# A vision-transformer layer on one core: the last lift on GpSimd, host-laid positions, and the class token's products in column groups

## The chip, the core and the metric

One core of a Trainium2 chip. The metric is device microseconds of one launch. Engines are named as in the profile: PE (TensorE), DVE (VectorE), ACT (ScalarE), POOL (GpSimd), SP (SyncE, which here issues DMAs).

## The reference

32 images of 3x64x64 are cut into 16 patches each and embedded to 256 features; a class token comes ahead, so there are 32 x 17 rows. Then one attention layer (16 heads of 64, 4 key heads, rotary positions, causal mask) and one feed-forward layer whose weights are rounded to three values and whose activations are rounded to 8 bits per row.

```python
h = _L0_tok_ref(x, L0_tok_W, L0_tok_b, L0_tok_pos_emb)      # patches @ W.T + b + pos_emb
h = jnp.concatenate([jnp.broadcast_to(cls_tok, (h.shape[0], 1, h.shape[2])), h], axis=1)
h = h + _L0_attn_ref(_layernorm(h, axis=-1), L0_attn_Wq, L0_attn_Wk, L0_attn_Wv, L0_attn_Wo)
h = h + _L0_ffn_ref(_layernorm(h, axis=-1), L0_ffn_w_gate, L0_ffn_w_up, L0_ffn_w_down)
# ffn: down(silu(gate(x)) * up(x)); each product takes round(x * 127/max|x|) and round(w/mean|w|) in -1..1
```

Because of the causal mask the class token sees only itself, and it is the same for all images: its row is computed once.

## The kernel before, in words

The 512 patch rows are four tiles of 128 rows (t = 1 to 4); the class token is tile 0 with one row. The whole program is written by hand as one list of calls per engine; each call waits on counting semaphores, and an engine runs its list strictly in order. The feed-forward goes through the tiles in the order 1, 2, 0, 3, 4 (`ORDER`, index k), so k = 2 is the class token and k = 4 (`TILES`) the last tile.

Front. SP issues the loads in one queue: six chunks of patches and embedding weight (`xw_sb`, L241), Wv and Wk, Wq, the rotary tables, the three feed-forward weights, Wo (L242 to L249). ACT's own queue carries `pw` (positions and bias), the class token in 8 copies and the unit matrix `eyef` (L1094 to L1096). PE starts with `WARM` = 8 matmuls on ones (L505), then the embedding (`embed`, L498) chunk by chunk. Behind chunk 1 a matmul with a picking matrix (L511) lays the 16 position rows plus bias out over 128 rows, and ACT copies them to `posb` (L1098). DVE adds `posb` to each embedded tile (`add_pos`, L614) and takes variances; POOL raises them to the power -1/2 (`inv_std`, L1181). POOL also clears `kb` and `vb` (L1238, L1247) and makes the low halves of the split weights (`split_lo`, L1187).

Middle. PE projects keys and queries in ten slots (`project`), DVE multiplies each by cosine and sine (`rotate`, L655), POOL adds them up (`combine`, L1197). Values go through device memory and back into `vb`. Scores per tile: DVE masks and takes the maximum, POOL subtracts it (`shift`, L1205), ACT takes exponentials (`exps`), DVE sums them (`sum_exps`, L693), POOL divides (`normalise`, L1213), PE transposes (L363), ACT copies (`copy_pT`), PE multiplies by values (`mix`, L381), ACT copies (`copy_oT`, L1006), PE applies Wo (`attend_out`, L399), DVE adds to the rows (`add_attended`, L701). For the class token `attend_out(0)` is a product of `vT` (L881, 8 equal columns) and a summed Wo. Between these ACT lifts and rounds the feed-forward weights (`lift_weights`, `round_weights`) and DVE clips them (`clip`).

Feed-forward, for each k: `norm2` on DVE (with one POOL power in it), `transpose_xq` on PE, `copy_xqT` on ACT, `gate_up` on PE, `silu` on ACT, `gate_product` on DVE, `product_scale` on DVE (row maximum L778, scale), `lift_product` on ACT (times scale plus a large constant, which rounds), `round_product` on POOL (minus the constant, to bf16, L1235), `transpose_g2` on PE, `copy_g2T` on ACT, `down` on PE (L489), `finish` on DVE (L832), store on SP (L276).

For the class token (k = 2) the 1024 features of gate and up are laid over 8 partitions of 128 columns: the row `xq_cls` stands between zeros, and for each of 8 blocks m a matmul (L426) with 8 weight columns, all zero but column m, adds the block's 128 outputs into row m. The row maximum is then spread over the partitions by a matmul with ones (`spread_largest`, L451).

The last tile has a shorter way: `last_product` on DVE, then its four quarters of 256 columns are lifted (`lift_last`), 0 and 2 by DVE, 1 and 3 by ACT (L1078), transposed as f32 (`transpose_last_g2`, L475), copied with the constant taken off (`copy_last_g2T`, DVE and ACT), and multiplied (`down(4)`). SP issues all five stores.

## Time and profile before

| what | us |
|---|---|
| runs of the kernel before (3) | 93.1, 93.82, 107.39 |
| median | 93.82 |
| the profiled execution: its own time | 93.38 |
| its span, first to last instruction | 91.4 |
| busy in the span: PE / DVE / ACT / POOL | 80.3 / 63.5 / 61.4 / 43.8 |

The span is what the trace covers; 93.38 is what the same execution took in all. The granted clock of PE was 0.993 on the mean. A row of a timeline gives start, duration from first start to last end of a merged group, engine, line, output and input names, and in brackets the idle time of the engine ahead of it with what ended it.

### The profile page before, as it was taken

The page shows a single profiled execution, that of the slowest core. Times are in us where ns is not written, and L with a number is a line of the kernel's source. Part 1 is how long each engine was busy: PE and PEld are TensorE (multiplying, and loading weights), DVE is VectorE, ACT ScalarE, POOL GpSimd, SP SyncE. Part 2 cuts the span into 40 slices and gives each one's busy share as a digit, 9 for nine tenths or more (in the row PEclk, how much of TensorE's full clock was granted, in tenths as well). Part 3 has the DMA queues.
Part 4 walks back from the last instruction along what each step waited for, and adds up shares of the span by engine and source line. Part 5 has one row for each costly group of instructions (what it writes and reads, how often), then busy time and mean ns, then how long its engine had stood idle before and what let it go on. Part 6 is the DMA issues. An engine that isn't in the chain of part 4 may idle for free.

```text
span 91.4 us, 2257 instructions
## 1 busy us (share of the span) xinstructions
PE 80.3 (88%) x850; PEld 66.2 (72%) x853; DVE 63.5 (70%) x181; ACT 61.4 (67%) x99; POOL 43.8 (48%) x60
## 2 busy tenths in 40 slices
PE   5999999999999999996999996989999886948900
PEld 5986786499999969985879883758798544436600
DVE  0021049751999999899218988989998788999910
ACT  0500482666199999797999878999992194976600
POOL 7909955789649964779603265030508031040000
PEclk9999999999999999999999999999999999999997
DMA  1899999999201104600000000000000000200152
GB/s 38 320 392 417 409 407 430 416 420 404 91 0 61 54 18 94 141 6 7 0 0 7 0 0 0 7 0 0 0 7 0 0 0 7 57 0 0 19 85 83
DMA packets 5773, 10.05 MB, mean 110 GB/s; under 512 B 2874, under 2 KB 4099, under 8 KB 5251
## 3 DMA queue, kind: packets, MB, share of 16 engines
q1 hardware_dynamic: 5554, 9.79, 29.4%
q10 hardware_dynamic: 208, 0.12, 0.6%
q8 instruction: 6, 0.10, 0.4%
q14 instruction: 5, 0.03, 0.1%
HBM read 8.83 MB, written 1.08 MB: 109 GB/s over the span
## 4 chain that ended last, share of the span: by engine, by line
DVE 36%; PE 27%; POOL 18%; issue 9%; ACT 4%; POOLq 1%; DVEq 0%
POOL qr L1197 11%; PE bank L498 8%; PE bank L505 4%; POOL rstd L1181 4%; DVE q L778 4%; PE bank L399 4%; DVE rs L655 4%; DVE g L754 3%; DVE stats L713 2%; POOL sc L1205 2%; PE bank L489 2%; DVE h_sb L832 2%; PE bank L289 2%; DVE h_sb L701 2%; PE bank L334 2%
## 5 line engine op out<-in xcount | busy, mean ns | idle before, releaser
L1181 POOL TENSOR_TENSOR rstd<-rstd,mhalf 128x1 f32<-128x1 f32 (+3 forms) x10 | 6.5, 648 | 20.1 <-DVE rstd L715 14.9
L399 PE MATMUL bank<-wo_sb,oT 128*128 128x256 f32 x64 | 14.7, 382 | 0.0
L399 PEld LDWEIGHTS bank<-wo_sb,oT 128*128 128x128 f32 x64 | 11.9, 190 | 1.8 <-DVE h_sb L701 0.2
L498 PE MATMUL bank<-xw_sb 128*128 128x256 f32 x48 | 11.3, 384 | 0.0
L498 PEld LDWEIGHTS bank<-xw_sb 128*128 128x128 f32 x48 | 8.9, 194 | 1.4 <-issue 0.3
L1197 POOL TENSOR_TENSOR qr<-rc,rs 128x256 f32<-128x256 f32 x8 | 7.4, 925 | 4.5 <-DVE rs L655 4.5
L1235 POOL TENSOR_SCALAR g2q<-rc 128x512 bf16<-128x512 f32 x6 | 3.7, 622 | 8.6 <-ACT rc L1057 8.5
L655 DVE TENSOR_TENSOR rc<-bank,tab_sb 128x512 f32<-128x512 f32 x10 | 6.7, 670 | 0.1
L655 DVE TENSOR_TENSOR rs<-bank,tab_sb 128x512 f32<-128x512 f32 x10 | 6.8, 678 | 0.0
L973 ACT COPY kb<-kr 32x544 f32<-32x544 f32 x8 | 5.3, 664 | 2.0 <-DVE kr L871 1.9
L334 PE MATMUL bank<-yT_hi,wq_hi 128*128 128x256 f32 x32 | 6.5, 284 | 0.0
L334 PE MATMUL bank<-yT_hi,wq_lo 128*128 128x256 f32 x32 | 6.4, 279 | 0.0
L334 PE MATMUL bank<-yT_lo,wq_hi 128*128 128x256 f32 x32 | 6.4, 279 | 0.0
L1197 POOL TENSOR_TENSOR qr<-rs,rc 128x256 f32<-128x256 f32 x8 | 5.9, 740 | 0.0
L1039 ACT ACTIVATE sg<-bank,q 128x512 f32<-128x512 f32 x8 | 5.4, 694 | 0.5 <-PE bank L441 0.3
L441 PE MATMUL bank<-tern_gate,xqT 128*128 128x512 bf16 x13 | 4.1, 379 | 1.8 <-ACT xqT L1022 1.4
L614 DVE TENSOR_TENSOR h_sb<-bank,posb 128x256 f32<-128x256 f32 x4 | 1.7, 422 | 5.2 <-PE bank L498 5.2
L1022 ACT ACTIVATE xqT<-bank,magic 128x256 bf16<-128x256 f32 x4 | 1.9, 467 | 4.9 <-PE bank L409 4.9
L1187 POOL TENSOR_TENSOR wq_lo<-wq_sb,wq_hi 128x512 fp32r<-128x512 f32 x4 | 5.1, 1304 | 0.1
L489 PE MATMUL bank<-tern_down,g2T 128*128 128x256 bf16 (+1 forms) x40 | 5.1, 273 | 0.0
L334 PEld LDWEIGHTS bank<-yT_hi,wq_hi 128*128 128x128 f32 x32 | 4.9, 189 | 0.0
L334 PEld LDWEIGHTS bank<-yT_lo,wq_hi 128*128 128x128 f32 x32 | 4.9, 188 | 0.0
(156 smaller groups left out, 208.8 us busy)
## 6 DMA issues: line engine op xcount, KB each, us to landing
xw_sb<-in_xw SPq DMA_DIRECT2D x6, 384.0 KB, 5.0
wq_sb<-in_wq SPq DMA_DIRECT2D x2, 512.0 KB, 8.2
raw_gate<-in_w_gate SPq DMA_DIRECT2D x1, 1024.0 KB, 10.3
raw_up<-in_w_up SPq DMA_DIRECT2D x1, 1024.0 KB, 12.2
raw_down<-in_w_down SPq DMA_DIRECT2D x1, 1024.0 KB, 14.2
wo_sb<-in_wo SPq DMA_DIRECT2D x1, 1024.0 KB, 16.3
wvk_sb<-in_wvk SPq DMA_DIRECT2D x1, 512.0 KB, 7.0
v_scratch<-v_sb SPq DMA_DIRECT2D x4, 128.0 KB
```

Of the source, the lines that this page charges most:

```text
L334: last = nc.tensor.matmul(bank[PROJ[s]][:, j * HALF:(j + 1) * HALF], w[:, c, j, :].bitcast(F32R), y[:, c, half * HALF:(half + 1) * HALF].b ...
L399: last = nc.tensor.matmul(bank[7][:, 0:C], oT[:, t % 2, k // R, k % R, :], wo_sb[:, k // R, k % R, :], start=k == 0, stop=k == 2 * R - 1)
L441: last = nc.tensor.matmul(bank[2 + 2 * half + i][0:n, :], xqT[:, k % 2, c, 0:n], tern[name][:, col:col + 512], start=c == 0, stop=c == CC - 1)
L489: last = nc.tensor.matmul(bank[DOWN_BANK[k]][0:n, 0:C], g2T[:, k % 2, c, 0:n], tern["down"][:, c * C:(c + 1) * C], start=c == 0, stop=c == ...
L498: last = nc.tensor.matmul(bank[t - 1][:, 0:C], xw_sb[:, c, tcols(t)], xw_sb[:, c, TOK:TOK + C], start=c == 0, stop=c == FC - 1)
L655: last = nc.vector.tensor_tensor(dst[:, s % 2, :, :].rearrange("p j (b n) -> p (j b) n", n=N), x, tab[:, :].unsqueeze(1).broadcast_to([P, ...
L973: last = nc.scalar.copy(kb[ps, :, bs, g * S:(g + 1) * S], kr[ps, :, :, :])
L1039: nc.scalar.activation(sg[0:n, k % 2, half * 512:(half + 1) * 512], bank[2 + 2 * half][0:n, :], ACT.Silu, scale=q1[0:n, t, 4:5]).then_inc( ...
L1181: nc.gpsimd.tensor_tensor(rstd[0:n, t, i, 1 + i:2 + 2 * i], rstd[0:n, t, i, 0:1 + i], mhalf[0:n, 0:1 + i], ALU.pow).then_inc(done, 1)
L1187: nc.gpsimd.tensor_tensor(lo.bitcast(F32R), w, hi, ALU.subtract).then_inc(w_lo_ready, 1)
L1197: last = nc.gpsimd.tensor_tensor(qr[:, j, bs, r - 1, :], left.rearrange("p (b n) -> p b n", n=N), right.rearrange("p (b n) -> p b n", n=N) ...
L1235: nc.gpsimd.tensor_scalar(g2q[0:n, k % 2, cols], g2m[0:n, cols], 1.0, -MAGIC, ALU.mult, ALU.add).then_inc(g2q_ready, 1)
```

## The change

Five things change.

1. The last quarter of the last product (`lift_last(3)`) is done by POOL; ACT keeps quarter 1. The store of the last tile is issued by ACT instead of SP.
2. The positions come from the host for all 128 rows, with the bias beside them (`pw_sb` 128 x 2 x 256), loaded by SP behind chunk 2. The matmul and ACT's copy go; POOL adds the two. `WARM` is 7.
3. The class token has 128 equal copies of its row where it had 8: one row is loaded by ACT early, 127 by SP behind Wo; `vT`, `norm2`, the maximum and the scales of the class token run over 128 partitions.
4. The class token's gate and up products go over four column groups of 32: QC = 2 blocks per group, each with 32 weight columns, to PSUM partitions 32q to 32q+31. Its transposed product goes to bank 7.
5. The lists of PE, DVE, ACT and POOL are put in another order between 40 and 82 us.

```diff
-CR = IC
+QR = 32
+QC = IC * QR // P
-WARM = 8
+WARM = 7
...
                 sp.dma_start(xw_sb[:, c, :], xw[c]).then_inc(ld_x[c], 16)
+                if c == 2:
+                    sp.dma_start(pw_sb[:, :, :], pw).then_inc(ld_pw, 16)
...
             sp.dma_start(wo_sb[:, :, :, :], wo).then_inc(ld_wo, 16)
+            sp.dma_start(h_sb[1:P, 0, :], cls_tok[1:P, :]).then_inc(ld_copies, 16)
...
-            for k, t in enumerate(ORDER):
+            for k, t in enumerate(ORDER[:-1]):
...
-                        for m in range(CR):
+                        for m in range(QC):
                             for c in range(CC):
-                                col = c * INNER + m * P
-                                last = nc.tensor.matmul(bank[2 + i][0:CR, 0:P], xq_cls[:, c, CR - 1 - m:2 * CR - 1 - m],
-                                                        tern[name][:, col:col + P],
-                                                        start=m == 0 and c == 0, stop=m == CR - 1 and c == CC - 1)
+                                for q in range(P // QR):
+                                    col = c * INNER + (q * QC + m) * P
+                                    last = nc.tensor.matmul(bank[2 + i][q * QR:(q + 1) * QR, 0:P],
+                                                            xq_cls[:, c, QR - 1 - m:2 * QR - 1 - m],
+                                                            tern[name][:, col:col + P],
+                                                            start=m == 0 and c == 0, stop=m == QC - 1 and c == CC - 1)
...
-                pe.wait_ge((lifted_by_dve, lifted_by_act)[j % 2], j // 2 + 1)
+                pe.wait_ge(*((lifted_by_dve, 1), (lifted_by_act, 1), (lifted_by_dve, 2), (lifted_by_pool, 1))[j])
...
-                if c == 1:
-                    pe.wait_ge(ld_pw, 16)
-                    nc.tensor.matmul(bank[7][:, 0:C], pw_sb[:, 0:P], pw_sb[:, P:P + C],
-                                     start=True, stop=True).then_inc(pos_psum, 1)
```

The list of PE:

```diff
+            mix(2)
             scores(3)
-            mix(2)
             scores(4)
+            transpose_xq(0, (proj_read, 9))
             attend_out(2, (h1_ready, 2))
-            transpose_xq(0, (proj_read, 9))
             transpose_probs(3, (pT_ready, 2))
             gate_up(0)
+            mix(3)
+            transpose_xq(1, (sg_ready, 1))
             transpose_probs(4, (pT_ready, 3))
-            transpose_xq(1, (sg_ready, 1))
-            mix(3)
             gate_up(1)
...
             attend_out(4, (h1_ready, 4))
+            transpose_g2(0, (pT_ready, 4))
             spread_largest(2)
             transpose_xq(3, (sg_ready, 5))
-            transpose_g2(0, (pT_ready, 4))
+            transpose_g2(1, (g2T_ready, 2))
             gate_up(3)
             down(0, (oT_ready, 8))
             transpose_xq(4, (sg_ready, 7))
-            transpose_g2(1, (g2T_ready, 2))
             gate_up(4)
+            transpose_g2(2, (h1_ready, 5))
             down(1, (oT_ready, 8))
-            transpose_g2(2, (g2T_ready, 4))
-            transpose_g2(3, (g2T_ready, 6))
+            transpose_g2(3, (g2T_ready, 4))
```

The list of DVE:

```diff
+            clip(0, 0)
             rotate(9)
-            clip(0, 0)
...
+            clip(1, 1)
             sum_exps(4)
-            clip(1, 1)
             norm2(1)
             gate_product(0)
             norm2(2)
             product_scale(0)
+            gate_product(1)
+            norm2(3)
+            product_scale(1)
+            gate_product(2)
             clip(2, 0)
-            gate_product(1)
-            product_scale(1)
+            largest_of_class(2)
             clip(2, 1)
-            norm2(3)
-            gate_product(2)
-            largest_of_class(2)
             product_scale(2)
             norm2(4)
+            gate_product(3)
             finish(0)
-            gate_product(3)
             product_scale(3)
```

The list of ACT:

```diff
-            act.dma_start(pw_sb[:, :], pw).then_inc(ld_pw, 16)
-            act.dma_start(h_sb[0:CR, 0, :], cls_tok).then_inc(ld_cls, 16)
+            act.dma_start(h_sb[0:1, 0, :], cls_tok[0:1, :]).then_inc(ld_cls, 16)
             act.dma_start(eyef[:, :], eye_f).then_inc(ld_eyef, 16)
-            act.wait_ge(pos_psum, 1)
-            nc.scalar.copy(posb[:, :], bank[7][:, 0:C]).then_inc(posb_ready, 1)
...
+            exps(2)
             copy_pT(1)
-            exps(2)
             lift_weights(0, 1)
             copy_oT(1)
+            lift_weights(1, 0)
             round_weights(0, 1)
-            lift_weights(1, 0)
-            lift_weights(1, 1)
             copy_pT(2)
             round_weights(1, 0)
+            lift_weights(1, 1)
+            copy_oT(2)
             round_weights(1, 1)
-            copy_oT(2)
-            lift_weights(2, 0)
+            copy_xqT(0)
             exps(3)
             exps(4)
+            lift_weights(2, 0)
             nc.scalar.activation(ahead[:, :], mask_sb[:, 0:1], ACT.Silu)
-            copy_xqT(0)
             copy_pT(3)
             silu(0)
+            copy_xqT(1)
+            copy_pT(4)
+            copy_oT(3)
             lift_weights(2, 1)
-            copy_xqT(1)
-            copy_oT(3)
             silu(1)
-            round_weights(2, 0)
-            copy_pT(4)
             lift_product(0)
             copy_xqT(2)
-            round_weights(2, 1)
+            round_weights(2, 0)
             copy_oT(4)
             silu(2)
+            round_weights(2, 1)
             lift_product(1)
+            copy_g2T(0)
             copy_xqT(3)
-            copy_g2T(0)
+            lift_product(2)
             silu(3)
-            lift_product(2)
...
             lift_last(1)
-            lift_last(3)
             copy_last_g2T(1)
             copy_last_g2T(3)
+            act.wait_ge(out_ready, TILES + 1)
+            act.dma_start(out[(ORDER[TILES] - 1) * TI:ORDER[TILES] * TI, 1:S, :], o_sb[:, ORDER[TILES], :])\
+                .then_inc(last_stored, 16)
```

The list of POOL:

```diff
             inv_std(0, 0, var_ready, rstd_ready, 0)
+            pool.wait_ge(ld_pw, 16)
+            nc.gpsimd.tensor_tensor(posb[:, :], pw_sb[:, 0, :], pw_sb[:, 1, :], ALU.add).then_inc(posb_ready, 1)
             nc.gpsimd.memset(vb[:, :, :], 0.0).then_inc(vb_zero, 1)
...
             shift(1)
+            normalise(1)
             shift(2)
-            normalise(1)
             combine(7)
+            normalise(2)
             combine(8)
-            normalise(2)
             combine(9)
...
             round_product(3)
+            lift_last(3)
```

POOL's `lift_last` waits for the scale and for the rounding of product 3, then does one `tensor_scalar` (times the scale, plus the constant) on its 256 columns:

```python
nc.gpsimd.tensor_scalar(g2m[:, cols], g2[:, 0, cols], q1[:, ORDER[TILES], 3:4], MAGIC,
                        ALU.mult, ALU.add).then_inc(lifted_by_pool, 1)
```

## Rows read from the trace of the kernel before

**Rows 1.** Windows: stretch, busy PE, PEld, DVE, ACT, POOL, clock, DMA share, GB/s.
```profile
62.00:68.00 6.00, 6.00 (x112) 5.16 (x110) 5.62 (x14) 5.72 (x10) 1.24 (x2) 1.00 0.01 3
```

**Rows 2.** Chain that ended last, in order of time: start, us, what.
```profile
39.89 2.84 POOL qr L1197 x4
42.73 0.62 POOL pp L1213
...
82.90 1.95 PE bank L489 x16
...
86.75 0.48 DVE h_sb L832
```

**Rows 3.** Front: SP, PEld and PE of the timeline; the chunks' landing (tile view).
```profile
0.72 2.88 SPq L241 DMA_DIRECT2D xw_sb<-in_xw  x6
1.03 3.78 PE L505 MATMUL bank<-ones 128*128 128x128 f32 x16 [1.03 <-DVE ones L842]
4.40 3.47 PEld L498 LDWEIGHTS bank<-xw_sb 128*128 128x128 f32 x16
8.20 0.69 PE L511 MATMUL bank<-pw_sb 32*128 32x256 f32 x2
8.82 1.99 PE L498 MATMUL bank<-xw_sb 128*128 128x256 f32 x8
...
DMA to landing us min/median/max: 3.5/5.0/6.2
```

**Rows 4.** Front: POOL and DVE of the timeline, up to tile 1's power.
```profile
7.05 0.55 POOL L1181 TENSOR_TENSOR rstd<-rstd,mhalf 1x1 f32<-1x1 f32 x1 [2.38 <-DVE eyeb L847]
7.56 3.50 POOL L1247 MEMSET vb<- 98x4096 f32 x1
...
11.82 1.29 POOL L1187 TENSOR_TENSOR wv_lo<-wvk_sb,wv_hi 128x512 fp32r<-128x512 f32 x1 [0.53 <-ACT wv_hi L958]
...
12.56 0.42 DVE L614 TENSOR_TENSOR h_sb<-bank,posb 128x256 f32<-128x256 f32 x1 [4.72 <-PE bank L498]
...
13.93 0.57 POOL L1181 TENSOR_TENSOR rstd<-rstd,mhalf 128x1 f32<-128x1 f32 x1 [0.82 <-DVE rstd L629]
```

**Rows 5.** Middle, timeline: combine, copy of vT, sum of exponentials, mix, copy of oT.
```profile
31.20 0.75 POOL L1197 TENSOR_TENSOR qr<-rs,rc 128x256 f32<-128x256 f32 x1
...
31.75 0.16 DVE L881 COPY vT<-bank 128x16 f32<-128x16 f32 x1
...
41.14 0.44 DVE L693 TENSOR_REDUCE ssum<-ex 128x16 f32<-128x272 f32 x1
...
41.51 1.16 PE L381 MATMUL bank<-pT,vb 34*64 34x64 f32 x64
...
42.72 1.07 ACT L1006 COPY oT<-bank 128x512 f32<-128x512 f32 x2 [0.47 <-PE bank L381]
```

**Rows 6.** DVE of the timeline between 72 and 77 us.
```profile
72.46 0.15 DVE L776 TENSOR_REDUCE q<-bank 8x1 f32<-8x8 f32 x1 [0.48 <-PE bank L451]
...
73.19 0.42 DVE L701 TENSOR_TENSOR h_sb<-bank,h_sb 128x256 f32<-128x256 f32 x1
...
76.12 0.35 DVE L729 TENSOR_SCALAR xm<-dx,q 128x256 f32<-128x256 f32 x1 [0.29 <-DVE q L726]
```

**Rows 7.** Class products (line view) and attend_out(4) (timeline).
```profile
L426 PEld LDWEIGHTS bank<-tern_gate,xq_cls x16: 83/87/88, 66.1 to 66.9; 128*8 128x8 bf16 x16
L426 PE MATMUL bank<-tern_gate,xq_cls x16: 219/219/220, 66.1 to 66.9; 128*8 128x128 bf16 x16
...
68.02 3.72 PE L399 MATMUL bank<-wo_sb,oT 128*128 128x256 f32 x16
```

**Rows 8.** Tail of the timeline: last transposes, POOL's last rounding, the last two stores.
```profile
81.12 1.33 POOL L1235 TENSOR_SCALAR g2q<-rc 128x512 bf16<-128x512 f32 x2 [4.82 <-ACT rc L1057]
...
84.69 1.04 PE L475 MATMUL bank<-eyef,rc 128*128 128x128 f32 x8
...
86.99 1.27 SPq L276 DMA_DIRECT2D out<-h_sb  x2
```

81 lines of the change are left out of this document (41 added, 40 removed).

## The prediction

> **What bounds the kernel now.** I read the windows first, then the chain that ended last, then the timeline engine by engine around each edit. The windows show that no engine alone is the bound: between 62 and 68 us PE is busy 6.00 of 6.00, DVE 5.62, ACT 5.72, at a granted clock of 1.00 [rows 1]. So time is won only where the chain runs, and the chain changes engine often. Up to 12.5 us it is PE: warming matmuls, then the patch embedding [rows 3]. Later it passes through POOL: four combining instructions from 39.89 and the normalising of tile 2 from 42.73 [rows 2]. Then come the DVE queue, nearly without a hole from 54 to 84 us, and a tail of PE matmuls and DVE. The last instruction that computes is the finish of the last tile at 86.75 [rows 2]; the stores follow. The profiled execution took 93.38 us, of which 91.4 are the span; 1.98 lie around it. The median of the runs shown is 93.82, so 93.38 is an ordinary execution, and I subtract from it.
>
> **Front: one warming matmul and the position matmul go.** Sixteen records of warming take 3.78 us; a matmul is two, so 0.43 us for one [rows 3]. But the embedding also waits for its first chunk: issued at 0.72, with 3.5 us as the shortest time to landing, it is there at about 4.22, and the first weight load starts at 4.40 now [rows 3]. So this edit gives 0.18 to 0.43; I take 0.18. The position matmul stands at 8.20 and the next embedding matmul at 8.82: 0.62 go with it, less a little where the queue now runs on; I take 0.57. PE thus reaches the first sum with positions (DVE at 12.56 [rows 4]) 0.75 us earlier. What could take this back:
> - The positions are now 256 KB in SP's queue behind chunk 2, where 48 KB in ACT's queue were. Every later load lands later. Six chunks of 384 KB land 3.5 to 6.2 us after their issue, spread over 2.9 us of issues [rows 3], so about 1.1 us a chunk, and 256 KB are 0.7 us. Chunks 3 to 5 then land at about 8.2 to 10.1; PE wants them one after the other from about 10.0 (8.82 plus 1.99, less 0.75), so they are hidden. The 127 class rows go last in that queue, behind wo, and are needed only by the class token's residual sum, past 34 us.
> - POOL now adds the positions, queued ahead of the memset of vb, of the low half of Wv, and of the power for tile 1. The positions land at about 7.0 and the sum lasts some 0.75 (one of the same shape took 0.75 [rows 5]). POOL: power until 7.60, sum until 8.35, memset of 3.50 until 11.85, a small one of at most 0.3 (an estimate: it fits between 11.06 and 11.82), the low half of 1.29 until 13.45, power of tile 1 until 14.0, against 14.5 now [rows 4]. POOL gains only 0.5 there, but DVE has a second tile's sum and statistics ahead of the use, so I charge nothing. Cost if that cover is gone: 0.25. If eyef lands earlier, as the first big load of ACT's queue, it is less.
>
> From there to 35 us the DVE and POOL queues hold the same work in the same order and move as one. One thing grows: the copy of vT has 256 elements instead of 16. It took 0.16 at 31.75 [rows 5]; a PSUM read of 128x256 on DVE took 0.42 [rows 4]. DVE waits there anyway until POOL's combine ends at 31.95 [rows 5], so of the 0.26 some 0.1 is on the path. Bounds 0 to +0.26; I take +0.1. The class sum with positions over 128 partitions costs DVE nothing, since its time goes with columns.
>
> **Middle: normalising tile 2 ahead of the combines.** Today POOL shifts tile 2, then normalises tile 1, then runs two combines (four instructions, 2.84 us) and then normalises tile 2, which ends at 43.35 and lets PE transpose [rows 2]. With the new order the shift of tile 2 stands behind the normalising of tile 1, about 0.2 us later for the first combine. The exponentials come ahead of the copy of pT(1) on ACT; DVE's sum for tile 2 is ready at about 41.7 as now (41.14 plus 0.44 and a reciprocal [rows 5]); only one combine is ahead, so tile 2 is normalised by 42.4 instead of 43.35. PE cannot use all of that: its mix of tile 1 lasts from 41.51 to 42.67 and the copy of oT can only then start [rows 5]. attend_out(1) starts near 43.3 instead of 43.93. That is 0.65 us at the residual sum of tile 1. Moving transpose_xq(0) ahead of attend_out(2) costs PE 0.3, but DVE is busy with the exponential sums until then, so its next norm still starts 0.65 earlier. Bounds: 0.3 (PE keeps its 0.3) to 0.8.
>
> **DVE queue from 54 to 84 us.** The same instructions are there, in another order, so the 0.65 is carried and only holes can add. Today: 0.48 of idle before the class maximum, and 0.29 before the xm of tile 4, while POOL rounds the class product [rows 6]. In the new order clip(2,1) covers the spreading matmul, and POOL's rounding falls elsewhere. Carried forward with their own durations, the norm of tile 4 starts at 72.2 to 72.4 instead of 73.19 [rows 6], so some 0.25 of the first hole are closed, and a little of the second. I take 0.3; bounds 0 and the 0.77 of both. gate_product(3) ahead of finish(0) only lets PE start gate_up(4) earlier, which is not late.
>
> Class products in column groups: 32 matmuls as before, now over four groups of 32 columns. They span 66.09 to 68.02 now, 60 ns each, with loads of 87 ns lying under them [rows 7]. If the groups run side by side they take perhaps 0.7, as the mix's 64 records on quarter arrays took 1.16 [rows 5]; if not, 1.93 again. PE frees attend_out(4) by at most 0.6, since ACT's copy of oT(4) is then last; of this DVE sees 0.0 to 0.3. I take 0.
>
> The Trainium skill ("TensorE: Matmul & The Clock Gate", Part 3) says that a weight load overlaps running matmuls only when it goes to another row group; here all loads use all rows. This trace disagrees for the kernel before: 87 ns loads at a 60 ns pace. By the page the products would lose time instead; this is the third rival below.
>
> **Tail: the lift on POOL and the store on ACT.** POOL needs for 256 columns some 0.35 to 0.65 (two of 512 columns took 1.33 [rows 8]). It is free, and starts with DVE's lift. The transposes of the last product stand behind down(2) and down(3), which last 1.95 from 82.90 [rows 2], and start at 84.69 [rows 8]; all four lifts are ready before PE reaches them, with ACT or with POOL. So the change in the title is worth nothing: I take 0, bounds -0.1 to +0.3 (POOL slowed beside DVE). PE's tail moves with DVE's queue. SP issues the last two stores one after the other from 86.99, 1.27 for both [rows 8], so the last begins near 87.63, while the finish ends at 87.23 [rows 2]. ACT is idle and issues at once: 0.35 (bounds 0 to 0.4).
>
> **Sum.** -0.75 +0.1 -0.65 -0.3 +0 -0.35 = -1.95, so 93.38 - 1.95 = 91.4 us.
>
> **Rivals.**
> 1. ACT becomes the bound in the middle. lift_weights(2,0) moves behind the exponentials, ahead of the table load, and lift_weights(2,1) ahead of silu(1). Carried forward in the new order (copy of oT(3), lift, two halves of silu), silu(1) ends near 62.5 and DVE takes its second half near 63.0: some 0.4 of slack, an estimate. For it: ACT is at 5.72 of 6.00 just there [rows 1]. Against: the work is the same as now. If ACT is late by 0.9, the middle and the DVE term are lost: 93.38 - 0.75 + 0.1 - 0.35 = 92.4.
> 2. The front does not pay: the positions land late and hold POOL, whose power for tile 1 is needed at once. If the wait is over 0.75 us longer than I have it, the whole front is gone: 92.1. For it: 256 KB for 48. Against: SP's queue lands in order, and the chunks behind are not needed before.
> 3. Slower: the class products lose their overlap. If each load waits for the matmul ahead, 32 x (87 + 60 ns) = 4.7 us instead of 1.93. With the shift of this stage they start near 65.0, so they end at 69.7, attend_out(4), 3.7 us long [rows 7], at 73.4, the spread near 74.3, and the norm of tile 4 starts near 75.2, 2 us later than now: 93.38 + 2.0 - 0.65 - 0.35 = 94.4. It decides from about 3.7 us for the products; below, the kernel is not slower. If each load waits for the whole 219 ns of the matmul [rows 7], it is 9.8 us and a time near 99. For it: a new form on PE. Against: the loads of today overlap.
> 4. Better: groups side by side, no POOL disturbance, the full 0.43 of warming: 90.7.
>
> **Chances.** Forecast 0.50 (own range 90.8 to 92.0), better 0.12, ACT 0.15, front 0.13, class products 0.10. A measurement of this kernel tells about 2% from no change; from 93.82 that is 91.9. Faster by over 2%: 0.40 of the forecast, 0.12, 0.02 and 0.01, thus 0.55. Slower by over 2% (above 95.7): 0.05 of the class rival, with the longer serial form, and 0.01 of the front's, 0.06. Within: 0.39. The range from 90.3 to 93.0 leaves out rival 3 and some of each end.
>
> **What would show it.** Right: the first sum with positions near 11.8; the normalising of tile 2 ahead of combine(8) and attend_out(1) 1.3 us earlier than now; the class products at 2 us or less; lifts ready before the last transposes; the last store issued by ACT within 0.1 of the finish. Wrong: POOL idle on the positions' load after 8 us; DVE idle before gate_product(1); PE busy over 3 us with the class products; the last transposes waiting for POOL.

## The result, and the profile after

The changed kernel takes 92.50 us (median of 12 runs) where the kernel before takes 94.02 in the same session (12 runs): a ratio of 0.9876, 95% interval 0.9846 to 0.9905. The ratio is taken over the undisturbed executions alone (107.39 us of the kernel before and 158.34 us of the changed one are among those left out), so it is not the quotient of the two medians. That is a gain of 1.2%, clear of the noise, and about 60% of the forecast one. The profiled execution went from 93.38 to 92.55, so by 0.83 where 1.95 were forecast; its span from 91.4 to 90.7.

To see where the time went, the span is cut at three instructions that both kernels have: ACT's first scaling of a patch tile (end of the front), DVE's residual sum of tile 1 (end of the middle's first chain), and the end of DVE's last finish. In the timeline of the kernel before (start, duration, engine, line, operation, output and inputs, and in brackets the idle time ahead of it):

```profile
15.03 0.60 ACT L951 ACTIVATE y_sb<-h_sb,rstd 128x256 f32<-128x256 f32 x1 [1.73 <-DVE rstd L635]
...
47.59 0.42 DVE L701 TENSOR_TENSOR h_sb<-bank,h_sb 128x256 f32<-128x256 f32 x1 [2.29 <-PE bank L399]
...
85.88 1.35 DVE L832 SCALAR_TENSOR_TENSOR h_sb<-bank,q,h_sb 1x256 f32<-1x256 f32 x3
```

The changed kernel has them at 15.23, 47.40 and 85.03 to 86.38 (rows below). The last finish before ends at 85.88 + 1.35 = 87.23.

| stretch | before, us | after, us | difference | forecast |
|---|---|---|---|---|
| start to first scaling | 15.03 | 15.23 | +0.20 | -0.75 |
| first scaling to residual sum of tile 1 | 32.56 | 32.17 | -0.39 | -0.55 |
| residual sum to end of last finish | 39.64 | 38.98 | -0.66 | -0.30 |
| last finish to end of span | 4.17 | 4.32 | +0.15 | -0.35 |
| span | 91.4 | 90.7 | -0.70 | -1.95 |

(The remaining 0.13 of the 0.83 lie around the span.) The two inner stretches gave 1.05 where 0.85 were forecast. The two outer ones were to give 1.10 and cost 0.35.

The front of the changed kernel, timeline of DVE, ACT and POOL:

```profile
12.77 0.42 DVE L613 TENSOR_TENSOR h_sb<-bank,posb 128x256 f32<-128x256 f32 x1 [5.96 <-PE bank L501]
...
11.95 0.62 ACT L959 CAST wv_hi<-wvk_sb 128x512 fp32r<-128x512 f32 x1 [0.52 <-DMA wvk_sb<-in_wvk]
...
15.23 0.60 ACT L952 ACTIVATE y_sb<-h_sb,rstd 128x256 f32<-128x256 f32 x1 [0.86 <-DVE rstd L634]
...
7.81 0.72 POOL L1256 TENSOR_TENSOR posb<-pw_sb 128x256 f32<-128x256 f32 x1 [1.24 <-DMA pw_sb<-in_pw]
...
12.65 1.27 POOL L1188 TENSOR_TENSOR wv_lo<-wvk_sb,wv_hi 128x512 fp32r<-128x512 f32 x1 [0.43 <-ACT wv_hi L959]
14.14 0.58 POOL L1182 TENSOR_TENSOR rstd<-rstd,mhalf 128x1 f32<-128x1 f32 x1 [0.21 <-DVE rstd L628]
```

These answer to [rows 4]. The first sum with positions comes at 12.77 instead of 12.56, although a matmul of 0.62 is gone. ACT now waits for Wv and Wk to land (11.95; they were there when it came to them before), so the low half of Wv starts at 12.65 instead of 11.82. Where that wait comes from, the issues and landings of Wv and Wk show (SP's timeline, then the DMA view with its microseconds from issue to landing), the kernel before first:

```profile
3.65 0.43 SPq L242 DMA_DIRECT2D wvk_sb<-in_wvk  x1
wvk_sb<-in_wvk SPq DMA_DIRECT2D x1, 512.0 KB, 7.0
...
4.00 0.46 SPq L242 DMA_DIRECT2D wvk_sb<-in_wvk  x1
wvk_sb<-in_wvk SPq DMA_DIRECT2D x1, 512.0 KB, 7.9
```

They land at 10.65 before and at 11.9 after. The sum with positions came late because PE took longer over fewer matmuls. Windows of 1 us, embedding line alone (busy PE and PEld with instructions in flight, granted clock, DMA share, GB/s):

```profile
4.40:5.40 1.00, 1.00 (x3) 0.82 (x3) 1.00 0.97 328
5.40:6.40 1.00, 1.00 (x4) 0.74 (x3) 1.00 0.72 254
6.40:7.40 1.00, 1.00 (x4) 0.81 (x3) 1.00 1.00 357
7.40:8.40 1.00, 1.00 (x6) 0.89 (x5) 1.00 1.02 402
```

Three or four matmul records a microsecond up to 7.4, six behind that. The weight loads of this line start 0.43 us apart at first and 0.22 apart from 7.2 on: half pace, as at the lower level of 1.2 GHz, and then the pace of 2.4 GHz, while the granted clock reads 1.00 in every row.

From the middle to the last finish, timelines of POOL, PE and DVE:

```profile
41.94 0.70 POOL L1214 TENSOR_TENSOR pp<-ex,srec 128x272 f32<-128x272 f32 x1 [0.31 <-DVE srec L695]
...
43.67 3.69 PE L399 MATMUL bank<-wo_sb,oT 128*128 128x256 f32 x16 [0.20 <-ACT oT L1007]
...
65.49 0.41 PE L427 MATMUL bank<-tern_gate,xq_cls 128*32 128x128 bf16 x16
65.73 0.40 PE L427 MATMUL bank<-tern_up,xq_cls 128*32 128x128 bf16 x16
66.61 3.69 PE L399 MATMUL bank<-wo_sb,oT 128*128 128x256 f32 x16 [0.49 <-ACT oT L1007]
...
47.40 0.42 DVE L702 TENSOR_TENSOR h_sb<-bank,h_sb 128x256 f32<-128x256 f32 x1 [0.75 <-PE bank L399]
...
71.84 0.29 DVE L777 TENSOR_REDUCE q<-bank 128x1 f32<-128x128 f32 x1 [0.42 <-PE bank L453]
...
72.73 0.42 DVE L702 TENSOR_TENSOR h_sb<-bank,h_sb 128x256 f32<-128x256 f32 x1
...
75.40 0.35 DVE L730 TENSOR_SCALAR xm<-dx,q 128x256 f32<-128x256 f32 x1
...
85.03 1.35 DVE L833 SCALAR_TENSOR_TENSOR h_sb<-bank,q,h_sb 1x256 f32<-1x256 f32 x3
```

The normalising of tile 2 starts at 41.94 instead of 42.73 [rows 2], and attend_out(1) now waits for ACT's copy of oT (0.20) and not for POOL. The class token's products take 0.64 us (65.49 to 66.13) instead of 1.93 [rows 7]; PE then waits 0.49. DVE's hole at the class maximum is still 0.42 against 0.48, and the 0.29 ahead of the xm of tile 4 is gone [rows 6].

The tail, against [rows 8], timelines of POOL, PE, SP and ACT:

```profile
83.03 0.48 POOL L1227 TENSOR_SCALAR rc<-g,q 128x256 f32<-128x256 f32 x1 [1.48 <-DVE q L808]
...
83.80 1.06 PE L478 MATMUL bank<-eyef,rc 128*128 128x128 f32 x8
...
86.14 0.61 SPq L277 DMA_DIRECT2D out<-h_sb  x1
...
86.41 0.70 ACTq L1174 DMA_DIRECT2D out<-h_sb  x1
```

POOL's lift is ready at 83.51, before PE starts the last transposes at 83.80, behind down(3). ACT issues the last store 0.03 after the finish, as forecast; the span ends 4.32 after the finish all the same.

### The profile page after: what moved, and what is told of

The parts are those of the page before. It is cut to its first block, busy times and chain, and to the rows that moved or that the text cites. A ratio compares the mean times of both kernels' runs of the same rounds, so it can differ in the third digit from the quotient of the medians.

```text
span 90.7 us, 2254 instructions
## 1 busy us (share of the span) xinstructions
PE 80.1 (88%) x849; PEld 65.4 (72%) x849; DVE 63.4 (70%) x181; ACT 60.6 (67%) x97; POOL 45.2 (50%) x62
## 4 chain that ended last, share of the span: by engine, by line
PE 38%; DVE 33%; issue 10%; POOL 9%; ACT 6%; DVEq 0%; POOLq 0%
PE bank L501 9%; PE bank L399 8%; DVE rs L654 5%; DVE q L779 4%; PE bank L508 4%; DVE rc L654 4%; POOL rstd L1182 3%; DVE g L755 3%; PE bank L334 3%; ACT rc L1058 3%; PE bank L381 2%; PE bank L351 2%; POOL g2q L1243 2%; PE bank L492 2%; PE bank L291 2%
## 5 line engine op out<-in xcount | busy, mean ns | idle before, releaser
L399 PEld LDWEIGHTS bank<-wo_sb,oT 128*128 128x128 f32 x64 | 11.9, 190 | 2.7 <-issue 1.1
L1182 POOL TENSOR_TENSOR rstd<-rstd,mhalf 128x2 f32<-128x2 f32 (+2 forms) x10 | 6.5, 651 | 13.4 <-DVE rstd L716 10.0
L501 PE MATMUL bank<-xw_sb 128*128 128x256 f32 x48 | 12.5, 418 | 0.0
L501 PEld LDWEIGHTS bank<-xw_sb 128*128 128x128 f32 x48 | 10.0, 214 | 1.5
L952 ACT ACTIVATE y_sb<-h_sb,rstd 128x256 f32<-128x256 f32 (+1 forms) x5 | 3.0, 601 | 4.7 <-DVE rstd L634 4.7
L1058 ACT ACTIVATE rc<-g,magic,q 128x512 f32<-128x512 f32 x6 | 4.6, 807 | 2.0 <-DVE q L783 2.0
L443 PE MATMUL bank<-tern_gate,xqT 128*128 128x512 bf16 x16 | 4.8, 381 | 0.7 <-ACT xqT L1023 0.6
## 6 DMA issues: line engine op xcount, KB each, us to landing
raw_up<-in_w_up SPq DMA_DIRECT2D x1, 1024.0 KB, 12.6
```

Of the source, the lines that this page charges most:

```text
L399: last = nc.tensor.matmul(bank[7][:, 0:C], oT[:, t % 2, k // R, k % R, :], wo_sb[:, k // R, k % R, :], start=k == 0, stop=k == 2 * R - 1)
L501: last = nc.tensor.matmul(bank[t - 1][:, 0:C], xw_sb[:, c, tcols(t)], xw_sb[:, c, TOK:TOK + C], start=c == 0, stop=c == FC - 1)
L1058: nc.scalar.activation(g2m[0:n, cols], g2[0:n, k % 2, cols], ACT.Identity, scale=q1[0:n, t, 3:4], bias=magic[0:n, 0:1])\
L1182: nc.gpsimd.tensor_tensor(rstd[0:n, t, i, 1 + i:2 + 2 * i], rstd[0:n, t, i, 0:1 + i], mhalf[0:n, 0:1 + i], ALU.pow).then_inc(done, 1)
```

## The experiments

The kernel before was run again beside each group (medians 93.62 to 93.85), so ratios to it are compared, or places in the traces.

**One more warming matmul.** `WARM = 8` in the changed kernel.

> The changed kernel with one more warming matmul (8). The changed kernel's trace has embedding matmuls 0.43 us apart from 4.2 to 7.1 us, 0.22 us apart after that. Theory 'warming': one matmul fewer leaves PE at half speed longer; with 8 the step to 0.22 us falls near 4.6 us as in the kernel before, the first sum with positions starts near 12.0 us instead of 12.77, and the time falls by 0.7 to 0.8 us, to a ratio near 0.980 of the kernel before. Rival 'chance': the moment of the step does not depend on the eighth matmul; the step falls anywhere from 4.4 to 7.1 us, the time stays within 0.4 us of the changed kernel's (0.9876) or rises by 0.43.

92.49 us, ratio 0.989 (0.985 to 0.993): no change in time. In its trace PE ran at five to seven records a microsecond from 4.4 on, and the first sum came 1.03 earlier. Yet DVE, ACT and POOL show:

```profile
11.74 0.42 DVE L613 TENSOR_TENSOR h_sb<-bank,posb 128x256 f32<-128x256 f32 x1 [5.59 <-PE bank L501]
...
12.26 0.62 ACT L959 CAST wv_hi<-wvk_sb 128x512 fp32r<-128x512 f32 x1 [2.19 <-DMA wvk_sb<-in_wvk]
...
12.96 1.28 POOL L1188 TENSOR_TENSOR wv_lo<-wvk_sb,wv_hi 128x512 fp32r<-128x512 f32 x1 [0.44 <-ACT wv_hi L959]
14.20 0.58 POOL L1182 TENSOR_TENSOR rstd<-rstd,mhalf 128x1 f32<-128x1 f32 x1
...
15.13 0.60 ACT L952 ACTIVATE y_sb<-h_sb,rstd 128x256 f32<-128x256 f32 x1 [0.44 <-DVE rstd L634]
```

DVE has tile 1's variance at 13.03 (its last step starts at 12.88 and lasts 0.15), but the power starts only at 14.20, with no idle time ahead of it on POOL: it stands behind the low half of Wv, which waited for the landing. The first scaling comes at 15.13 where it came at 15.23 with a first sum a microsecond later. Here the front's gain goes. (That the two are so close is in part chance: Wv and Wk landed some 0.3 later in this run, and ACT starts the high half at 12.26 and not at 11.95.)

**Seven warming matmuls in the kernel before.** `WARM = 7` there.

> The kernel before with 7 warming matmuls instead of 8 and nothing else. Theory 'warming': the embedding runs 0.43 us apart until about 7 us, the first sum with positions starts near 13.3 us instead of 12.56, ratio 1.005 to 1.010. Rival 'chance': the step falls at the same moment as with 8, the first sum with positions at 12.2 to 12.5, ratio 0.995 to 1.000.

93.34 us, ratio 1.000 (0.9955 to 1.0044). PE had its full pace from 4.4 on, as with eight. The moment of the step is not set by the eighth matmul; it differs between runs. Of the 17 traces of this study nine have the full pace within the window from 4.4 to 5.4, the other eight later, up to about 7.2.

**The last store issued by SP again.**

```diff
-            for k, t in enumerate(ORDER[:-1]):
+            for k, t in enumerate(ORDER):
...
-            act.dma_start(out[(ORDER[TILES] - 1) * TI:ORDER[TILES] * TI, 1:S, :], o_sb[:, ORDER[TILES], :])
```

> The changed kernel with the last store issued by SP again, behind the store of tile k=3. Theory 'landing': the last store's end is set by its landing beside the other stores, not by the moment of its issue; from the last finish to the end of the span 4.2 to 4.3 us as in both kernels, ratio 0.987 to 0.989. Rival 'issue' (the prediction's step): the issue is 0.35 to 0.4 us later and the time rises by as much, ratio near 0.992.

92.32 us, ratio 0.9889 (0.9833 to 0.9945). SP's and DVE's timelines:

```profile
86.27 1.27 SPq L277 DMA_DIRECT2D out<-h_sb  x2
...
85.16 1.35 DVE L832 SCALAR_TENSOR_TENSOR h_sb<-bank,q,h_sb 1x256 f32<-1x256 f32 x3
```

The last finish ends at 86.51, SP's second issue begins near 86.9, and the span ends at 90.8: 4.29 behind the finish, as with ACT's store (4.32). Which engine issues it is worth nothing here. What the end does follow in the traces is SP's store of the tile ahead (k = 3), which stands in SP's queue behind the class token's store: in all 17 traces of this study the span ends 4.3 to 4.7 after that store's issue. In the two where this issue came late (at 86.22 in the run with the last lift on ACT, at 86.55 in the run with POOL's old order, within 0.03 of ACT's own issue or behind it), the span ended 4.58 and 4.91 behind the finish. That this store sets the end was not tried by itself.

**The last lift on ACT again.**

```diff
-                pe.wait_ge(*(..., (lifted_by_dve, 2), (lifted_by_pool, 1))[j])
+                pe.wait_ge(*(..., (lifted_by_dve, 2), (lifted_by_act, 2))[j])
...
             lift_last(1)
+            lift_last(3)
```

> The changed kernel with quarter 3 of the last lift on ACT again, behind quarter 1. Theory 'covered': the last transposes stand behind down(3) on PE and start at the same distance from it; no difference, ratio 0.985 to 0.990. Rival 'late lift': ACT's second lift comes after PE is free, the fourth pair of transposes waits 0.1 to 0.4 us, ratio 0.989 to 0.992.

92.42 us, ratio 0.9878 (0.9796 to 0.9959). The last transposes start at 83.67 and take 1.04, again right behind down(3). The lift on POOL is covered, as forecast. It is not free for DVE: DVE's two lifts take 0.83 together beside POOL's and 0.62 in this run, but from the last tile's scale to the end of the last finish it is 3.53 with POOL's lift and 3.49 here.

**The old positions in the changed kernel.**

```diff
-                if c == 2:
-                    sp.dma_start(pw_sb[:, :, :], pw).then_inc(ld_pw, 16)
...
+                if c == 1:
+                    pe.wait_ge(ld_pw, 16)
+                    nc.tensor.matmul(bank[7][:, 0:C], pw_sb[:, 0:P], pw_sb[:, P:P + C], ...)
...
+            act.dma_start(pw_sb[:, :], pw).then_inc(ld_pw, 16)
...
+            nc.scalar.copy(posb[:, :], bank[7][:, 0:C]).then_inc(posb_ready, 1)
...
-            nc.gpsimd.tensor_tensor(posb[:, :], pw_sb[:, 0, :], pw_sb[:, 1, :], ALU.add)
```

> The changed kernel with the positions laid and summed as before (48 KB on ACT's queue, a product on PE, a copy on ACT). Theory 'front worthless' (256 KB ahead of Wv and Wk make these land late, at 12.0 to 12.3 us, and POOL then holds the power of tile 1 behind the low half of Wv, so PE's 0.6 us are lost): Wv and Wk land before 11.2, POOL's low half of Wv starts before 12.0, the power of tile 1 waits for DVE and not for POOL, the first scaled tile (ACT) starts at 14.8 to 15.1 as with the new positions, and the time is within 0.25 of the changed kernel's, 92.2 to 92.7 us. Theory 'front pays' (my forecast): the time is 0.5 to 0.6 longer, about 93.1.

92.53 us, ratio 0.9872 (0.9815 to 0.9928), the changed kernel's own ratio. Its POOL and ACT:

```profile
11.58 1.27 POOL L1196 TENSOR_TENSOR wv_lo<-wvk_sb,wv_hi 128x512 fp32r<-128x512 f32 x1 [0.53 <-ACT wv_hi L964]
13.60 0.56 POOL L1190 TENSOR_TENSOR rstd<-rstd,mhalf 128x1 f32<-128x1 f32 x1 [0.74 <-DVE rstd L633]
...
14.70 0.60 ACT L957 ACTIVATE y_sb<-h_sb,rstd 128x256 f32<-128x256 f32 x1 [1.39 <-DVE rstd L639]
```

With 48 KB for 256 the low half of Wv starts at 11.58 and the power waits for DVE, not for POOL. The new positions bought 0.6 us of PE and paid for it with a late Wv: nothing is left.

**POOL's powers first.** The powers of tiles 1 and 2 ahead of the low half of Wv, nothing else.

```diff
-            split_lo(0, wv_sb, wv_hi[:, :, :], wv_lo[:, :, :])
             inv_std(1, 0, var_ready, rstd_ready, 1)
             inv_std(2, 0, var_ready, rstd_ready, 2)
+            split_lo(0, wv_sb, wv_hi[:, :, :], wv_lo[:, :, :])
             split_lo(1, wk_sb, wk_hi[:, :, :, :], wk_lo[:, :, :, :])
             inv_std(3, 0, var_ready, rstd_ready, 3)
```

> The changed kernel with POOL's powers of tiles 1 and 2 ahead of the low half of Wv. Theory 'POOL holds': where PE runs the embedding at full pace early (first sum with positions before 12.0) the power of tile 1 starts within 0.2 us of DVE's variance, about 1.1 us earlier than 14.2; ACT's scaling then waits behind the high halves of Wq until about 14.7, so it gains 0.45 of 15.15, and the time falls by 0.3 to 0.45, to about 92.0. Where PE turns fast only after 7 us, nothing is gained. Theory 'hidden anyway' (the low half of Wv is then late for PE, or a later wait takes it back): no gain, 92.3 to 92.6.

92.88 us, ratio 0.9934 (0.9897 to 0.9972): slower than the changed kernel by 0.006 in the ratio (the two intervals barely overlap), which neither theory expected. The edit moved the hold to tile 3 (POOL and DVE):

```profile
16.63 1.31 POOL L1188 TENSOR_TENSOR wk_lo<-wvk_sb,wk_hi 128x512 fp32r<-128x512 f32 x1
17.85 0.59 POOL L1182 TENSOR_TENSOR rstd<-rstd,mhalf 128x1 f32<-128x1 f32 x1
...
18.48 0.21 DVE L634 TENSOR_SCALAR rstd<-stats,rstd 128x1 f32<-128x1 f32 x1 [1.15 <-POOL rstd L1182]
```

Tile 1's power started at 13.48, right behind DVE, but tile 3's now stands behind both low halves and holds DVE for 1.15.

**Powers first, and the scaling first on ACT.** In addition tile 3's power ahead of the low half of Wk, and on ACT:

```diff
-            for r in range(2):
-                split_hi(wq_sb[:, 0, :, r, :, :], wq_hi[:, :, r, :, :], ld_wq[0])
             norm1(1)
+            split_hi(wq_sb[:, 0, :, 0, :, :], wq_hi[:, :, 0, :, :], ld_wq[0])
             copy_yT(1)
             norm1(2)
+            split_hi(wq_sb[:, 0, :, 1, :, :], wq_hi[:, :, 1, :, :], ld_wq[0])
```

> As the run before, and on ACT the scaling of tile 1 ahead of the high halves of Wq (one behind the scaling of tile 1, one behind that of tile 2), and on POOL the power of tile 3 ahead of the low half of Wk. Theory 'POOL and ACT hold': with the first sum at 11.7 to 12.0 the first scaling starts at about 14.2, 0.9 earlier than 15.15, and the time falls by 0.7 to 0.9 against the changed kernel, to about 91.6; this is the front's gain that my forecast counted. Theory 'hidden anyway': some 92.4, with the projections of Wq and Wk waiting for their halves.

92.14 us, ratio 0.985 (0.9806 to 0.9895), the lowest median of all kernels. POOL, ACT and DVE:

```profile
13.04 0.57 POOL L1182 TENSOR_TENSOR rstd<-rstd,mhalf 128x1 f32<-128x1 f32 x1 [0.58 <-DVE rstd L628]
...
14.13 0.60 ACT L952 ACTIVATE y_sb<-h_sb,rstd 128x256 f32<-128x256 f32 x1 [0.81 <-DVE rstd L634]
...
83.96 1.35 DVE L833 SCALAR_TENSOR_TENSOR h_sb<-bank,q,h_sb 1x256 f32<-1x256 f32 x3
```

The first sum comes at 11.67, as in the run with eight warming matmuls (11.74). The first scaling comes at 14.13, 1.0 earlier than there (15.13), and nearly all of it reaches the end: the last finish ends at 85.31 against 86.25, the span at 89.7 against 90.6. So in this trace the hold on POOL and ACT is what kept the front's gain. In time it is not shown: by the ratios some 0.25 are gained, the interval overlaps the changed kernel's, and the profiled run was the fastest of its six. A later full pace of PE in the others would explain it, but they have no trace. Two later runs with the same orders on POOL and ACT (below: the positions behind the sixth chunk, and the identity's load on SP's queue) end their last finish at 85.68 and 85.77, 0.5 to 0.6 ahead of 86.25.

**POOL's old order in the middle.**

```diff
             shift(1)
-            normalise(1)
             shift(2)
+            normalise(1)
             combine(7)
-            normalise(2)
             combine(8)
+            normalise(2)
```

> The changed kernel with POOL's order of before in the middle (shift of tile 2 ahead of the normalising of tile 1, two combines ahead of the normalising of tile 2); the other engines' orders stay new. Theory 'normalising': attend_out(1) starts 0.4 to 0.9 later than 43.67 and waits for the transposes of tile 2's probabilities, and the time is 0.4 to 0.7 longer, about 92.9 to 93.1. Theory 'the other lists carry it': attend_out(1) within 0.15 of 43.67 and a time of 92.3 to 92.6.

92.96 us, ratio 0.9939 (0.9909 to 0.9969): some 0.5 longer than the changed kernel, by the medians and by the ratios, inside what 'normalising' expected. PE's timeline:

```profile
43.18 0.61 PE L363 MATMUL bank<-eyef,pp 128*98 128x128 f32 x4 [0.99 <-POOL pp L1214]
43.63 3.62 PE L399 MATMUL bank<-wo_sb,oT 128*128 128x256 f32 x16
```

PE waits 0.99 for the normalising and then starts attend_out(1) at 43.63. That is the place expected by the other theory, but the first scaling was at 14.54 in this run, 0.69 earlier than in the changed kernel. From the first scaling to attend_out(1) it is 29.09 against 28.44, so 0.65 longer. In this one trace the early start hides the loss up to the last finish, which ends at 86.29 (86.38 in the changed kernel); its span is longer by the tail (4.91). So the loss in time rests on the medians and ratios of 12 runs.

**All four old orders in the changed kernel.** The lists of PE, DVE, ACT and POOL of before, from the middle to the tail; for instance on DVE:

```diff
-            gate_product(1)
-            norm2(3)
-            product_scale(1)
-            gate_product(2)
             clip(2, 0)
-            largest_of_class(2)
+            gate_product(1)
+            product_scale(1)
             clip(2, 1)
+            norm2(3)
+            gate_product(2)
+            largest_of_class(2)
```

> The changed kernel with the four written-out orders of before (PE, DVE, ACT and POOL) from the middle to the tail; front, column groups, the lift on POOL and the store on ACT stay as changed. Theory 'orders' (the 1.06 us that the trace gained between the first residual sum and the last finish come from the orders alone, and the front, the column groups, the lift and the store give nothing): the ratio to the kernel before is within 0.4% of 1, about 93.3 to 93.9 us. Theory 'shared' (the column groups or the front carry a part): 92.7 to 93.1.

93.97 us, ratio 1.0058 (1.0018 to 1.0099). With the old orders the whole gain is gone and a little more, just beyond the 0.4% that 'orders' allowed. DVE's timeline:

```profile
47.41 0.42 DVE L702 TENSOR_TENSOR h_sb<-bank,h_sb 128x256 f32<-128x256 f32 x1 [2.30 <-PE bank L399]
...
72.69 0.29 DVE L777 TENSOR_REDUCE q<-bank 128x1 f32<-128x128 f32 x1 [0.75 <-PE bank L453]
...
86.19 1.32 DVE L833 SCALAR_TENSOR_TENSOR h_sb<-bank,q,h_sb 1x256 f32<-1x256 f32 x3
```

From its first scaling (14.84) to the residual sum it takes 32.57, as before (32.56). From there to the end of the last finish it takes 40.10, against 39.64 before and 38.98 after: positions, column groups, the lift and the store give nothing without the orders, and 0.46 are lost. Up to the residual sum of tile 4 the loss is 0.57 (26.17 against 25.60), and DVE idles 0.75 there ahead of the class maximum instead of 0.48; that the class token over 128 partitions is the cause is read from these rows and was not tried by itself.

**Column groups one after the other.**

```diff
-                        for m in range(QC):
-                            for c in range(CC):
-                                for q in range(P // QR):
+                        for q in range(P // QR):
+                            for m in range(QC):
+                                for c in range(CC):
```

> The changed kernel with the class token's products one column group after the other (eight matmuls in a row to the same 32 columns) instead of the four groups in rotation; the same 32 matmuls. Theory 'side by side' (0.64 us came from four groups at work at once): the products take 1.3 to 2.0 us as those of before did (1.93). Theory 'narrow matmuls' (a 32-column matmul is short by itself): 0.6 to 0.8 us. Time in both: 92.3 to 92.7, since attend_out(4) then starts up to 0.9 later, but DVE takes its sum only at 72.73, 2.4 after it ended at 70.3.

92.45 us, ratio 0.9887 (0.9816 to 0.9958). The products still take 0.66 (first matmul at 65.70, last ending at 66.36), which speaks for 'narrow matmuls', but only four matmuls in a row went to a group (not the eight that the expectation counted), so a queue of its own for each group would do the same. This run did not decide it; the next one does.

**All class products to one column group.**

```diff
-                                    last = nc.tensor.matmul(bank[2 + i][q * QR:(q + 1) * QR, 0:P],
+                                    last = nc.tensor.matmul(bank[2 + i][0:QR, 0:P],
```

> The changed kernel with all 32 matmuls of the class token's products written to the first 32 rows of their bank (one column group), the four parts summed there; the other 96 rows are not computed. The run with the groups in turn had four matmuls in a row to a group (not eight), 16 matmuls in 0.225 us of starts, and this could be four groups with queues of their own. Theory 'side by side': one group must take all 16 matmuls of a product, 55 to 60 ns each as those of before, so 1.7 to 2.0 us for both products. Theory 'narrow matmuls' (a 32-column matmul is short wherever it goes): 0.6 to 0.75 us. The time in both is 92.2 to 92.9, since attend_out(4) is not what DVE waits for.

92.66 us (two runs), ratio 0.9882 (0.9747 to 1.0016). PE's timeline:

```profile
65.46 1.07 PE L427 MATMUL bank<-tern_gate,xq_cls 128*32 128x128 bf16 x16
66.37 1.06 PE L427 MATMUL bank<-tern_up,xq_cls 128*32 128x128 bf16 x16
67.36 3.72 PE L399 MATMUL bank<-wo_sb,oT 128*128 128x256 f32 x16
```

The same 32 matmuls with the same loads (97 ns) take 1.97 us in one group and 0.64 in four: the groups run side by side. attend_out(4) starts 0.75 later, right behind the products, but DVE takes its sum only 0.10 later (72.83 against 72.73), and the two runs show no longer time: with these orders the column groups are worth 0.1 us at most in the trace.

**Positions behind the sixth chunk.** As with powers and scaling first; the load moved from `c == 2` to `c == FC - 1`, POOL's sum of the positions behind its memsets.

> As the run with powers and scaling first, and the positions' load behind the sixth chunk instead of the third, POOL's sum of the positions behind its memsets. Theory 'queue' (the 256 KB delay chunks 4 to 6, the last of which landed at 10.9 and held PE): the last chunk lands 0.5 to 0.8 earlier, the first sum comes at 11.2 to 11.7 instead of 11.67 and the time falls to 91.7 to 92.1. Theory 'PE bound': first sum unchanged, 92.1 to 92.3; if the positions land after 11.0 the sum waits for POOL, 92.4.

92.35 us, ratio 0.9877 (0.9815 to 0.994): no gain. The last chunk was issued 0.48 earlier (3.06 against 3.54) and landed 7.3 us after its issue as with the earlier place, so near 10.4 instead of 10.9, as 'queue' expected; the positions landed at 11.0. The first sum all the same came at 12.04, in a trace in which PE had its full pace only from about 5.8 us on and waited for no chunk.

**The identity's load on SP's queue,** once in the changed kernel and once with powers and scaling first.

```diff
                 if c == 2:
                     sp.dma_start(pw_sb[:, :, :], pw).then_inc(ld_pw, 16)
+                    sp.dma_start(eyef[:, :], eye_f).then_inc(ld_eyef, 16)
...
-            act.dma_start(eyef[:, :], eye_f).then_inc(ld_eyef, 16)
```

> The changed kernel with the identity's load (64 KB) issued by SP behind the positions instead of by ACT. In every kernel with the new positions the DMAs move only 200 to 300 GB/s from about 4.0 to 6.5 us, where the kernel before and the one with the old positions moved 350 to 430. Theory 'second queue' (the identity's small packets, now alone and early in ACT's queue, slow the chunks): from 4.0 to 6.5 us 370 GB/s or more, Wv and Wk land 0.5 to 0.8 earlier (ACT's high half of Wv at 11.2 to 11.7), and the time falls by 0.3 to 0.6, to 91.9 to 92.2. Theory 'positions' (the 256 KB themselves or where they lie are read slowly): still 200 to 300 GB/s, ACT's high half of Wv at 12.0 to 12.8, 92.3 to 92.8.

92.60 us, ratio 0.9898 (0.9847 to 0.9949). From 4.0 to 5.5 us the DMAs moved 242 to 281 GB/s, then 331 to 347; Wv's high half started at 12.36. 'Second queue' falls.

> The run with powers and scaling first, with the identity's load issued by SP as in the run before. Theory 'second queue': the last chunk lands at 10.3 or earlier instead of 10.9, the first scaling starts at 13.6 to 13.9 instead of 14.13, 91.6 to 91.9 us. Theory 'positions': 92.0 to 92.4 us.

92.30 us, ratio 0.9864 (0.9827 to 0.9901): inside 'positions'. The first scaling at 13.87 lies where 'second queue' expected it, but the last chunk landed at 10.6 and not by 10.3, and from 4.0 to 6.5 us the DMAs moved 227 to 346 GB/s. From that scaling to the residual sum of tile 1 the trace then takes 32.91 where the run with powers and scaling first takes 32.19; why was not found.

**The old positions with a padded array in DRAM.**

```diff
-        "pw": np.concatenate([pick, patch], axis=1),
+        "pw": np.pad(np.concatenate([pick, patch], axis=1), ((0, 139), (0, 0))),
```

> The run with the old front, with the positions' array in DRAM padded to 257 KB of which 48 KB are loaded as there. Theory 'place' (the arrays behind it lie elsewhere in DRAM and are then read slowly): 200 to 300 GB/s from 4.0 to 6.5 us and Wv and Wk landing after 11.5. Theories 'second queue' and 'positions read slowly': 350 to 430 GB/s as in the run with the old front, Wv and Wk there before 10.9.

One run, 93.25 us. Windows of its embedding line:

```profile
4.40:5.40 1.00, 1.00 (x3) 0.82 (x4) 1.00 1.03 407
5.40:6.40 1.00, 1.00 (x4) 0.82 (x3) 1.00 1.08 374
6.40:7.40 1.00, 1.00 (x5) 0.83 (x5) 1.00 1.03 406
```

374 to 407 GB/s, and Wv and Wk there at 10.8: 'place' falls too, in this one run. By chance this run shows something else. PE was at the low pace until about 7, and its first sum came at 13.45. The run with the old positions, with the same instructions and an early full pace, had it at 12.23. First scaling 15.92 against 14.70, profiled execution 93.25 against 92.03: all three differ by 1.22. With the old positions PE's pace reaches the end one to one. With the new ones it does not: 12.77 against 11.74 at the first sum (changed kernel, and with eight warming matmuls), but 92.55 against 92.54 for the two profiled executions. So the new positions help an execution in which PE gets its full pace late (first scaling 15.23 against 15.92) and cost one in which it gets it early (15.13 against 14.70).

## Why the prediction was wrong in size

**Front, -0.75 forecast, nothing in time.** This is the step that failed. The text counted what PE loses and then said of POOL: "POOL gains only 0.5 there, but DVE has a second tile's sum and statistics ahead of the use, so I charge nothing." It saw the queue on POOL, but not that its low half of Wv would itself wait. It worked POOL's times forward from the positions alone, and checked the loads behind them only for chunks 3 to 5. Wv and Wk land at 11.9 in the changed kernel (issued at 4.00, 7.9 to landing) instead of 10.65 (3.65 and 7.0). From there nearly all is fixed: landing, high half on ACT, 1.3 of low half on POOL, power, first scaling. In six of the eight further traces with the new positions and POOL's order unchanged there, the first scaling comes 2.85 to 2.87 after ACT starts the high half of Wv, whether that is at 11.67 or at 12.60 and whether the first sum comes at 11.45 or at 12.35; in the other two it is 2.97 and 3.16. Undoing the positions cost no time; taking POOL's and ACT's holds away gave the front's microsecond back in one trace. The terms for PE itself were about right: in the five traces with the new positions, 7 warming matmuls and an early full pace the first sum comes at 11.4 to 12.0, where about 11.8 was forecast. The chunks were not quite hidden, though: PE waits 0.26 for the last one in the run with powers and scaling first and 0.20 in the run with SP's last store. The second rival named this (positions late, POOL holds tile 1's power, whole front gone, 92.1) and is the case that came true, through the low half of Wv rather than the sum of the positions. What it lacked beside the front was the store; the other differences nearly cancel.

The forecast also took the PE durations of one execution as fixed. In the changed kernel's own profile PE ran the embedding's first 3 us at half pace. That cost some 0.4: its first scaling comes 3.28 after the start of Wv's high half, 0.41 more than in the six traces above, and in the run with all four old orders, where the high half starts at 11.98 and PE was early at full pace, it comes at 14.84 instead of 15.23. Without it the front would have gained some 0.2 of the forecast 0.75.

**Last store, -0.35 forecast, +0.15 measured.** The issue did move to 0.03 behind the finish. The step that failed is that an earlier issue ends earlier: the span ended 4.29 behind the finish with SP's store in the changed kernel and 4.32 with ACT's. The forecast looked at the last store alone; in the traces the end follows SP's store of the tile ahead, which the edit leaves where it was (not tried by itself).

**Copy of vT, +0.1 forecast.** It grew from 0.16 to 0.41 as worked out, but DVE's next multiplication starts 17.04 behind the first scaling where it started 17.02 behind it (32.27 and 32.05), so 0.02 of it shows; it was not tried alone.

**Middle, -0.65 forecast.** Right in mechanism, oversized. The stretch gained 0.39, against -0.55 with the copy of vT counted in. Putting POOL's order back cost 0.65 up to attend_out(1) and some 0.5 in time. The gain stops where it does because PE is next held by ACT's copy of oT (0.20 of idle).

**DVE, -0.30 forecast, -0.66 measured.** Undersized, and in part right by luck. The forecast put 0.25 on the hole ahead of the class maximum, and that hole stayed (0.42 of 0.48). From the residual sum of tile 1 to that of tile 2, 0.11 were won, and from there to that of tile 4 0.16 (18.25 against 18.41 from the 54.48 and 54.78 of tile 2). The larger part came behind it, with 0.04 lost again at the end: from that sum to the last tile's scale it takes 10.12 (72.73 to 82.85) instead of 10.55 (73.19 to 83.74), with the 0.29 ahead of xm closed and gate_product(3) ahead of the first finish. The last tile's scale, before and after:

```profile
83.74 0.20 DVE L809 SCALAR_TENSOR_TENSOR q<-q,wm 128x1 f32<-128x1 f32 x1
...
82.85 0.20 DVE L810 SCALAR_TENSOR_TENSOR q<-q,wm 128x1 f32<-128x1 f32 x1
```

**The title's edits, forecast at 0.** Right: the lift on POOL is covered by down(3), and the column groups by ACT's copy of oT(4) (0.49 of idle on PE) and by DVE's queue, which takes the sum of tile 4 only at 72.73. The first rival (ACT the bound) did not come: DVE takes gate_product(1) at 63.41 and waits for nothing. The third (class products slower) fell with 0.64 us.

The Trainium skill page quoted in the prediction ("TensorE: Matmul & The Clock Gate", Part 3) would have a load overlap matmuls only in another row group. The one-group run has 97 ns loads at a 57 ns pace with all rows in use, so the measurement decides against that sentence here. The same Part also lets a load run ahead into a background weight buffer; with that the trace would agree, though no run here shows such a buffer. Another page of the Trainium skill ("TensorEngine Tiling (Array Packing)", Key Properties) says that tiles of the array work independently and may load and multiply in parallel; the 0.64 against 1.97 us agree.

**What stayed open.** 208 KB more take 0.53 us at 400 GB/s, but Wv and Wk land at 11.6 to 12.6 in the thirteen traces with the new positions and at 10.6 to 10.9 in the four with the old ones. The positions' load itself costs about what was forecast: it lands 0.8 after the third chunk. The rest is lost ahead of it: the third chunk, which is issued before the positions, lands 5.0 to 6.0 us after its issue in the thirteen traces and 4.7 to 4.8 in the four. In every kernel with the new positions the DMAs moved mostly 200 to 350 GB/s between 4 and 6.5 us, where the old positions had mostly 350 to 430. This comes neither from the identity's queue, nor from the array's place in DRAM, nor from the positions' place among the chunks; where it comes from was not found.

## What to carry to other kernels

When a load grows, follow every load queued behind it to its first reader, and that reader's whole in-order queue: here the price of 208 KB stood in an instruction that has nothing to do with the positions, and it hit a one-column power behind it. An edit that takes work off the engine at the head of the chain gains only up to the next hold; put small instructions that others wait for ahead of long ones that nobody needs yet, and then look at the next tile too, since the hold may only move on. In a kernel of hand-written orders the order can be the whole of the gain: here the new instructions gave nothing without the four lists, and the lists gave all of it.
